# Adaptive-weight router kernel: which piece VectorE turns, where the scores are taken, and how weights and first loads are fetched

### Which function is being tuned?

```python
W = weights[condition]                       # (64, 128, 128)
h = einsum('bct,bcd->bdt', x, W)             # (64, 128, 2048), read as rows of length 2048
flat = h.reshape(-1, 2048)
logits = flat @ router_weight.T + router_bias    # 64 experts
scores = softmax(logits)
topk_w, topk_idx = top_k(scores, 8)
w_sum = topk_w.sum(-1, keepdims=True)
w_dense = zeros.at[rows, topk_idx].add(topk_w)
out = x + flat * w_sum + w_dense @ expert_bias
```

### What was edited?

- TURNED goes from 3 to 1: VectorE turns the second piece of a pair, in slots 0 and 1 of its step, in place of the fourth, in slots 4 and 5. TensorE then has no transposes in slots 2 and 3 in place of 6 and 7.
- On TensorE the score of slot 3 stands behind that slot's projection, in place of ahead of it. On VectorE adding the router bias moves behind the finish of slot 3, and the top-8 search to slot 4.
- The weights no longer come as one table of 16 matrices (from which GpSimd picked, copied and rounded each batch's); the DMA fetches each batch's own matrix (a ring of 8), ScalarE rounds its high part, GpSimd subtracts for the low part.
- The low part of the expert bias moves from GpSimd to VectorE (slot 6 of step 1), its high part on ScalarE from slot 5 to slot 4.
- At the beginning the router comes in two halves and x of the first pair in first pieces, second pieces and second halves; the table of 1 MB is not loaded; the loads of pairs 0, 1 and 2 are issued between the fetches of their weights.

Declarations of semaphores are left out.

```diff
@@ -42,9 +42,10 @@
 PIECE = 512
 LOWEST = -3.0e38
 XRING = 8
+WRING = 8
 UNROLL = 4
 EARLY = 2
-TURNED = 3
+TURNED = 1
 
 
 def adaln_router(nc, x, condition, weights, router_weight, router_bias, expert_bias, out):
@@ -79,14 +80,13 @@
         bias_sb = sb("bias_sb", [P, E])
         router_hl = sb("router_hl", [P, TB, 2, E], F32R)
         expert_hl = sb("expert_hl", [P, T], F32R)
-        w_all = sb("w_all", [P, S, D])
 
         x_sb = sb("x_sb", [P, XRING, T])
         x_turn = sb("x_turn", [P, 2, 2, GROUPS, RUN])
         x_hi = sb("x_hi", [P, 2, T], F32R)
         x_lo = sb("x_lo", [P, 2, T], F32R)
         out_sb = sb("out_sb", [P, 2, T])
-        w_sb = sb("w_sb", [P, 4, D])
+        w_sb = sb("w_sb", [P, WRING, D])
         w_hl = sb("w_hl", [P, 8, 2, D], F32R)
 
         xt_hi = sb("xt_hi", [P, 2, BLOCKS, 2, P], F32R)
...
@@ -234,21 +235,41 @@
                     sp.dma_start(x_turn[32 * a:32 * (a + 1), o % 2, :, :, :].rearrange("p r g s -> p (r g) s"),
                                  x_pairs[i, :, :, t0:t0 + RUN]).then_inc(x_turn_loaded[o % 2], 16)
 
-            sp.dma_start(router_sb, router_weight).then_inc(router_loaded, 16)
-
-            for h, landed in ((0, first_half_loaded), (1, x_loaded)):
-                for r in range(2):
-                    cols = slice(h * HALF, (h + 1) * HALF)
-                    sp.dma_start(x_sb[:, r, cols], x[r, :, cols]).then_inc(landed[r], 16)
-            load(0, 1, 0)
-            load(0, 1, 1)
+            def load_weights(m, o, r):
+
+                b = 8 * m + 2 * o + r
+                place = (2 * o + r) % WRING
+
+                s = sp.value_load(cond_sb[0:1, bass.ds(b, 1)], min_val=0, max_val=S - 1)
+                sp.dma_start(w_sb[:, place, :], weights[bass.ds(s, 1), :, :].rearrange("a c d -> c (a d)")
+                             ).then_inc(w_loaded[place], 16)
+
+            def load_first(r, cols, landed):
+                sp.dma_start(x_sb[:, r, cols], x[r, :, cols]).then_inc(landed[r], 16)
+
+            sp.dma_start(router_sb[:, 0:HALF], router_weight[:, 0:HALF]).then_inc(router_loaded[0], 16)
+            load_first(0, slice(0, PIECE), first_loaded)
+            sp.dma_start(router_sb[:, HALF:T], router_weight[:, HALF:T]).then_inc(router_loaded[1], 16)
+            load_first(1, slice(0, PIECE), first_loaded)
             sp.dma_start(cond_sb[:, :], condition).then_inc(cond_loaded, 16)
-            sp.dma_start(w_all[:, :, :], weights.rearrange("s c d -> c s d")).then_inc(w_loaded, 16)
+            for r in range(2):
+                load_first(r, slice(PIECE, HALF), second_loaded)
+            for r in range(2):
+                load_first(r, slice(HALF, T), x_loaded)
+            sp.wait_ge(cond_loaded, 16)
+            for r in range(2):
+                load_weights(0, 0, r)
+            for r in range(2):
+                load(0, 1, r)
+            for r in range(2):
+                load_weights(0, 1, r)
             sp.dma_start(bias_sb[:, :], router_bias.to_broadcast([P, E])).then_inc(bias_loaded, 16)
             for r in range(2):
                 sp.dma_start(expert_sb[r * E:(r + 1) * E, :], expert_bias).then_inc(expert_loaded, 16)
-            load(0, 2, 0)
-            load(0, 2, 1)
+            for r in range(2):
+                load(0, 2, r)
+            for r in range(2):
+                load_weights(0, 2, r)
             load_turned(0, 2)
             sp.wait_ge(router_in_ps, 1)
 
@@ -256,6 +277,7 @@
 
             for r in range(2):
                 load(0, 3, r)
+                load_weights(0, 3, r)
                 if r == 0:
                     load_turned(0, 3)
                 store(0, 0, r)
@@ -263,6 +285,7 @@
                 for i in range(UNROLL, 2 * UNROLL):
                     for r in range(2):
                         load(m, i, r)
+                        load_weights(m, i, r)
                         if r == 0:
                             load_turned(m, i)
                         store(m, i - 3, r)
@@ -287,8 +310,8 @@
                 r, n = v % 2, v // 2
                 if n == TURNED and not early(m, o):
                     return
-                if first(m, o) and n == 0:
-                    pe.wait_ge(first_half_loaded[r], 16)
+                if first(m, o) and n < PH:
+                    pe.wait_ge((first_loaded, second_loaded)[n][r], 16)
                 if n == (PH if first(m, o) else 0):
                     pe.wait_ge(x_loaded[(2 * o + r) % XRING], loads(m, o, r))
 
@@ -331,10 +354,10 @@
             def score(m, o):
 
                 i = 4 * m + o
-                pe.wait_ge(w_ready, 4 * i + 4)
+                pe.wait_ge(w_hl_ready, 2 * i + 2)
                 pe.wait_ge(z_ready, i + 1)
                 for r in range(2):
-                    last = pe.matmul(logits_ps[:, r * E:(r + 1) * E], w_sb[:, (2 * o + r) % 4, :],
+                    last = pe.matmul(logits_ps[:, r * E:(r + 1) * E], w_sb[:, (2 * o + r) % WRING, :],
                                      z_sb[:, r, :], start=True, stop=True)
                 last.then_inc(logits_in_ps, 1)
 
@@ -370,9 +393,10 @@
 
 
             pe.wait_ge(ident_ready, 1)
-            pe.wait_ge(router_loaded, 16)
             for t in range(TB):
                 q = t % (TB // 2)
+                if q == 0:
+                    pe.wait_ge(router_loaded[t // (TB // 2)], 16)
                 if t // BLOCKS == TURNED:
                     block_of_router = router_sb[:, TURNED * PIECE:(TURNED + 1) * PIECE].rearrange(
                         "e (k j) -> e j k", k=P)[:, t % BLOCKS, :]
@@ -391,14 +415,14 @@
                             turn_kept(m, 0)
                     elif new:
                         transposes(m, i, v)
-                    if mid and v == 3:
-                        score(m, i - 1)
                     if mid and v == 7 and i != 1:
                         turn_kept(m, i - 1)
                     if old:
                         if i == 2 and v == 0:
                             pe.wait_ge(expert_ready, 1)
                         project(m, i - 2, v)
+                    if mid and v == 3:
+                        score(m, i - 1)
                     if mid and v == 1:
                         turn_z(m, i - 1)
 
@@ -434,6 +458,12 @@
                 cols = slice(h * HALF, (h + 1) * HALF)
                 act.copy(x_hi[:, r, cols], x_sb[:, (2 * o + r) % XRING, cols]).then_inc(x_hi_ready, 1)
 
+            def w_high(m, o, r):
+                b = 8 * m + 2 * o + r
+                act.wait_ge(w_loaded[(2 * o + r) % WRING], 16 * (m + (2 * o + r) // WRING + 1))
+                wait(act, p_ready, PIECES * (b - 7))
+                act.copy(w_hl[:, (2 * o + r) % 8, 0, :], w_sb[:, (2 * o + r) % WRING, :]).then_inc(w_hi_ready, 1)
+
             def zt_copy(m, o):
                 i = 4 * m + o
                 act.wait_ge(routed, PIECES * (i + 1))
@@ -482,7 +512,10 @@
                 i = UNROLL + j
                 for v in range(SLOTS):
 
-                    if i == 1 and v == 5:
+                    if new and v == 3:
+                        for r in range(2):
+                            w_high(m, i, r)
+                    if i == 1 and v == 4:
                         act.wait_ge(expert_loaded, 32)
                         act.copy(expert_hl[:, :], expert_sb).then_inc(expert_hi_ready, 1)
                     if mid and v == 1:
@@ -592,18 +625,21 @@
                 i = UNROLL + j
                 for v in range(SLOTS):
 
+                    if mid and v == 4:
+                        dve.wait_ge(logits_ready, 4 * m + i)
                     if new:
                         xt_low(m, i, v)
+                    if mid and v == 4:
+                        top(m, i - 1)
+                    if i == 1 and v == 6:
+                        dve.wait_ge(expert_hi_ready, 1)
+                        dve.tensor_tensor(expert_hl[E:2 * E, :], expert_sb[E:2 * E, :],
+                                          expert_hl[E:2 * E, :].bitcast(F32),
+                                          ALU.subtract).then_inc(expert_ready, 1)
                     if mid and v == 7:
                         kept_low(m, i - 1)
                     if mid and v == 2:
                         z_sum(m, i - 1)
-                    if mid and v == 3:
-                        if i == 1:
-                            dve.wait_ge(bias_loaded, 16)
-                        add_bias(m, i - 1)
-
-                        dve.wait_ge(logits_ready, 4 * m + i)
                     if mid and v == 5:
                         keep(m, i - 1)
                     if old:
@@ -611,7 +647,9 @@
                             dve.wait_ge(expert_ready, 1)
                         finish(m, i - 2, v)
                     if mid and v == 3:
-                        top(m, i - 1)
+                        if i == 1:
+                            dve.wait_ge(bias_loaded, 16)
+                        add_bias(m, i - 1)
                     if new and (v + 2) // 2 == TURNED and not early(m, i):
```

(36 more changed lines are left out.)

### What did one profiled run look like?

How to read it: one execution, slowest core, us unless ns; L and a number is a source line. 1 busy time by engine, 2 the same in 40 slices (tenths; PEclk the granted TensorE clock), 3 DMA queues, 4 the chain that set the end, 5 groups by cost and what they waited for, 6 DMA issues and landing times.

```text
span 576.9 us, 12865 instructions
## 1 busy us (share of the span) xinstructions
PE 555.4 (96%) x3360; PEld 477.3 (83%) x3360; DVE 468.6 (81%) x1054; ACT 362.9 (63%) x772; POOL 392.5 (68%) x456
## 2 busy tenths in 40 slices
PE   5859999999999999999999999999999999999997
PEld 5748888888888888888888888888888888888865
DVE  2558888888888888888888888888888888888874
ACT  3457666767656676666676766667666667676552
POOL 0276677676668667667767766866766776776676
PEclk9879999999999999999999999999999999999999
DMA  8964988788988888998888998888899877889235
GB/s 307 312 148 183 285 270 258 282 266 283 313 257 277 269 272 277 297 268 279 260 284 266 279 314 256 277 264 277 281 295 288 263 266 277 271 270 315 121 147 218
DMA packets 61794, 152.81 MB, mean 265 GB/s; under 512 B 5266, under 2 KB 35986, under 8 KB 53650
## 3 DMA queue, kind: packets, MB, share of 16 engines
q1 hardware_dynamic: 61778, 152.62, 81.6%
HBM read 85.49 MB, written 67.11 MB: 265 GB/s over the span
## 4 chain that ended last, share of the span: by engine, by line
PE 92%; DMA 3%; ACT 1%; DVE 1%; issue 1%; SPq 1%; POOL 0%; POOLq 0%; ACTq 0%; DVEq 0%
PE zt_ps L314 20%; PE xt_ps L302 14%; PE p_ps L362 12%; PE p_ps L367 11%; PE p_ps L364 10%; PE p_ps L363 10%; PE p_ps L368 10%; DMA w_all<-L_cond_weights 3%; PE scores_ps L337 2%; PE scores_ps L346 1%; PE scores_ps L328 1%; DVE e_kept L558 1%; SPq L242 0%; ACT expert_hl L487 0%; ACT x_hi L435 0%
## 5 line engine op out<-in xcount | busy, mean ns | idle before, releaser
L658 POOL TENSOR_TENSOR x_lo<-x_sb,x_hi 128x512 fp32r<-128x512 f32 x256 | 325.7, 1297 | 138.6 <-ACT x_hi L435 137.8
L427 ACT CAST xt_hi<-xt_ps 128x512 fp32r<-128x512 f32 x256 | 149.4, 585 | 142.7 <-PE xt_ps L302 140.7
L513 DVE TENSOR_TENSOR xt_lo<-xt_ps,xt_hi 128x512 fp32r<-128x512 f32 x256 | 173.4, 678 | 77.5 <-ACT xt_hi L427 77.4
L579 DVE SCALAR_TENSOR_TENSOR out_sb<-p_ps,w_sum,x_sb 128x512 f32<-128x512 f32 x256 | 188.5, 736 | 11.7 <-PE p_ps L368 9.9
L435 ACT CAST x_hi<-x_sb 128x1024 fp32r<-128x1024 f32 x128 | 134.1, 1048 | 0.2 <-PE p_ps L368 0.2
L314 PE MATMUL zt_ps<-xt_hi,router_hl 128*128 128x256 f32 x512 | 129.7, 285 | 2.6 <-DVE xt_lo L513 2.5
L314 PE MATMUL zt_ps<-xt_lo,router_hl 128*128 128x256 f32 x512 | 129.2, 285 | 0.0
L302 PE MATMUL xt_ps<-ident,x_sb 128*128 128x128 f32 x784 | 118.9, 277 | 4.3 <-DVE xt_lo L513 4.3
L362 PE MATMUL p_ps<-x_hi,w_hl 128*128 128x512 f32 x256 | 119.6, 467 | 1.9 <-issue 0.5
L314 PEld LDWEIGHTS zt_ps<-xt_hi,router_hl 128*128 128x128 f32 x512 | 98.2, 192 | 8.6 <-DVE xt_lo L513 3.0
L302 PEld LDWEIGHTS xt_ps<-ident,x_sb 128*128 128x128 f32 x784 | 94.7, 144 | 12.7 <-DVE xt_lo L513 4.8
(11 more groups left out here) (40 smaller groups left out, 367.0 us busy)
## 6 DMA issues: line engine op xcount, KB each, us to landing
out<-out_sb SPq DMA_DIRECT2D x126, 512.0 KB, 3.9
x_sb<-x SPq DMA_DIRECT2D x62, 1024.0 KB, 6.6
x_turn<-x SPq DMA_DIRECT2D x120, 128.0 KB, 6.1
x_sb<-x SPq DMA_DIRECT2D x4, 512.0 KB, 6.9
out_sb<-L_ffn_expert_bias SPq DMA_DIRECT2D x2, 512.0 KB, 8.1
out<-out_sb SPq DMA_DIRECT2D x4, 256.0 KB, 2.5
x_sb<-L_ffn_router_weight SPq DMA_DIRECT2D x1, 512.0 KB, 5.2
bias_sb<-L_ffn_router_bias SPq DMA_DIRECT2D x1, 32.0 KB, 14.3
```

Of the source, the lines that this page charges most:

```text
L427: act.copy(xt_hi[:, n % 2, :, r, :], xt_ps[v % 4][:, :].rearrange("p (q c) -> p q c", c=P)).then_inc(xt_hi_ready, 1)
L513: dve.tensor_tensor(xt_lo[:, n % 2, :, r, :], xt_ps[v % 4][:, :].rearrange("p (q c) -> p q c", c=P), xt_hi[:, n % 2, :, r, :].bitcast(F32) ...
L579: dve.scalar_tensor_tensor(out_sb[:, r, cols], p_ps[n % 2][:, :], w_sum[:, o % 2, r:r + 1], x_sb[:, (2 * o + r) % XRING, cols], ALU.mult, ...
L658: pool.tensor_tensor(x_lo[:, r, cols], x_sb[:, (2 * o + r) % XRING, cols], x_hi[:, r, cols].bitcast(F32), ALU.subtract).then_inc(x_lo_read ...
```

### What were the times without the change?

| what | value |
|---|---|
| median of 3 runs | 578.3 us (577.3 to 578.7) |
| profiled execution, own time | 578.7 us |
| span of its trace | 576.9 us |
| PE busy | 555.4 us, 96% |
| DVE busy | 468.6 us, 81% |
| POOL busy | 392.5 us, 68% |
| ACT busy | 362.9 us, 63% |
| DMA moved | 152.81 MB, mean 265 GB/s |
| chain that ended last | PE 92%, DMA 3%, others 5% |

### What was predicted before the run?

TensorE was taken to bound the regular part, which gains nothing; in the beginning 2.4, 4 and 1.5 us make 7.9, less perhaps 1 for new costs: about 7 us less, 571 us, range 565 to 577.

### What happened to the run time?

New time over old: 0.968, so faster.

The changed kernel takes 558.99 us (median; 558.69 to 562.29) against 578.46 us, a ratio of 0.968 (95% interval 0.965 to 0.971): 19.5 us less, and below the range of the prediction. The profiled execution spans 556.9 us against 576.9.

What follows compares the result with a forecast made beforehand.

Steps and rivals of the forecast that it cites:

- I count nothing for the regular part: Regular part: TensorE, busy 370.94 of 372 us, bounds it and the change only moves its work between slots; no gain.
- VectorE's work is the same in sum: Regular part: the change leaves VectorE's total work as it was, 317.82 of 372 us busy; no gain counted.
- The rival: Step start: VectorE falls behind, TensorE waits 0.35 us in each of 30 steps, 10.5 us lost, 582 us; chance of slower 0.09.
- The beginning: Start of the kernel: waits and reduced clock give 7.9 us, possible new costs take 1 back; about 7 us less.
- TensorE's wait of 2.4 us for the picked weights: Beginning: TensorE's first wait, 2.41 us behind the weight table, is taken away; 2.4 us gained.
- The three later waits: Beginning: TensorE's waits for low parts of turned pieces (2.46, 2.34, 2.01 us), 6.8 in all, of which 4 gained.
- the expert bias, put 3 to 4 us earlier: Beginning: without 1 MB ahead of them, expert bias and pair 2 land an estimated 3 to 4 us earlier.
- The mean bandwidth times 1 MB: Beginning: the estimate of 3 to 4 us earlier loads, from 1 MB at the mean 265 GB/s.
- that keep at 3.66 us: Beginning: a VectorE keep, 3.66 us beside GpSimd's subtraction, that the low parts of turned pieces hang behind.
- this move as a possible loss: Beginning: VectorE's new subtraction of the expert bias, with the earlier need for pair 2's second copy, may give 1 us back.
- The reduced clock: Beginning: work at a reduced clock, 0.79 in this stretch, is mostly avoided; 1.5 us gained.

### Why was the prediction wrong?

- The direction was right, the size was not: 571 us forecast, 565 to 577, and 558.99 measured.
- The step that failed is "I count nothing for the regular part", from PE's 370.94 busy us of 372. The main cause of the outcome lies there: a step fell from 17.03 to 16.53 us, 15.5 us from the first projection on. In each step TensorE's first projection waited about 0.3 us for VectorE's finish of slot 6 (adding w_sum and x, which frees the PSUM bank of that projection), and about 0.17 us for the low part of the kept weights (the top-8 scores that multiply the expert bias), because VectorE ran behind after turning two blocks (1.1 us each) in slots 4 and 5. With the reordering of TensorE's and VectorE's work alone, weights and beginning as before, the kernel took 564.63 us (578.52 before); with just two VectorE instructions of slots 6 and 7 put earlier, and turning left where it was, 565.57 us. So the cause is VectorE's lateness at the end of the step.
- PE's busy time could not show these waits. The ends of matmuls are modelled: four transposes are drawn 0.60 us long where the next matmul starts 0.36 us after them, and a wait of 0.3 us falls almost whole into that overlap. So 370.94 of 372 us busy held 2273 matmuls before, and 372.00 held 2342 after.
- The trace of before did show them, elsewhere: the weight loads of the first and fourth matmul of a projection had 12.5 and 20.2 us of idle time (1.9 and 11.6 after), and weight loads were busy 319.87 of 372 us. The Trainium skill (Perfetto Trace Analysis, Identifying the Most-Contended Engine) says that the busy share of matmuls is no good measure of how near the limit a kernel is, and to use that of the weight loads, and the matmul work done against the peak, instead. The trace agrees: weight loads 86.0% before, 88.6% after (329.77 of 372), with matmuls at 99.7% and 100%. The reason that the Trainium skill gives there is that pipelined instructions look smaller in the trace; here they are drawn longer than the distance to the next one.
- "VectorE's work is the same in sum" was right (468.6 busy us before, 471.2 after) and beside the point. In one step of before it had idle time ahead of the turned pieces of slots 1 to 3 (0.93, 0.47 and 0.86 us) and none listed from slot 3 to slot 0 of the next step, 303.4 to 315.2 us. Where in the step it has the work decides.
- The rival, that turning in slots 0 and 1 makes VectorE late early in the step (582 us), named a real danger at the right place. With the turned piece moved alone the kernel took 588.52 us, since the score then waited for the sum of z; the score moved behind the projection is what removes it.
- The beginning was put at 7 us and gave 4.5 (first projection 39.65 to 35.18 us); with the beginning and the weights changed and the order of the regular part left as before, the kernel gained 4.4 us (574.09 against 578.52). Of the terms, TensorE's wait of 2.4 us for the picked weights was counted as gone, but 1.34 us of it stayed and the score of pair 0 came no earlier (22.88, then 23.37). The three later waits, 6.8 us of which 4 were counted, became one of 3.61 us, so this term was of about the right size, but not for the reason given: the expert bias, put 3 to 4 us earlier, was complete at 25.1 us; before, its two halves were issued from 16.05 us on and took 8.1 us (median), so it came at about the same time. The mean bandwidth times 1 MB was no measure for a beginning in which the condition (which matrix each batch picks) alone took 4.92 us to land and the weight fetches wait for it.
- What the beginning did gain came mostly from something named only in passing: the subtraction of the expert bias leaving GpSimd. Moved alone in the kernel before, it made it 574.88 us (579.63), as much as weights, loads and this subtraction together (574.09 against 578.52). What weights and loads would give without it no run shows. VectorE's keep, the step ahead of the kept weights, took 3.58 us beside GpSimd's subtraction and 0.22 us without it. The prediction had seen that keep at 3.66 us, but put the delay down to the order of the loads and booked this move as a possible loss.
- The reduced clock, put at 1.5 us, largely stayed: from 32 to 48 us the mean granted clock was 0.79 before and 0.83 after, behind waits of TensorE in both (the longest 2.46 and 3.61 us). With the subtraction of the expert bias moved alone it was 1.00 from 36 to 44 us (0.57 before), and the score of pair 1 came 4.3 us earlier with the first projection only 3.1. What share of the changed kernel's 4.5 us it has was not separated.

### What carries over to other kernels?

A busy share near 100% on TensorE is no proof that it doesn't wait: compare the starts of the same instruction in successive steps, look at the idle time of the weight loads, and count the matmuls that start in a window. On an engine that runs its stream in order, ask of each instruction who waits for it; what frees a bank or feeds TensorE goes ahead of what is needed later, and long work goes where the engine has idle time. A move that shortens one wait can lengthen another, so a turned piece and the score that depends on the engine turning it are moved together.

### What did the runs show of the hardware?

A VectorE operation with two inputs in SBUF and GpSimd's subtraction did not share time: VectorE's keep took 3.58 us beside GpSimd's 4.54 us subtraction, ending with it, and 0.22 us without. The same stands in all seven traces: in the four kernels in which GpSimd subtracts the expert bias one keep took 3.57 to 3.58 us, in the three in which VectorE does it none took more than 0.25. In those three VectorE's subtraction, 2.29 us with both inputs in SBUF, held GpSimd up in turn: one of its subtractions of x took 3.33 to 3.35 us, where the median is 1.30. The Trainium skill (SBUF — State Buffer, SBUF: two separate sides) calls the port pair of the two an exclusive lock for the whole instruction, which a VectorE operation with two SBUF inputs takes against a GpSimd operation that reads SBUF; the trace agrees. VectorE's subtraction of a turned piece, with one input in PSUM, took 0.66 to 0.69 us with GpSimd working beside it or not.
